# A mixture-of-experts block: loads of expert weights and slot rows cut to packets of 2 KB, slot transposes with fp32r operands

## The chip, the core and the metric

The kernel runs on one core of one Trainium2 chip. The core has five engines that run side by side: TensorE (PE; its weight load is shown as PEld), VectorE (DVE), ScalarE (ACT), GpSimd (POOL) and SyncE (SP), and 16 DMA engines that they feed through queues. The metric is the time of one execution on the device in microseconds (us); lower is better.

## What is computed

```python
# x: [4, 512, 512], all in float32; E=32 experts, K=4 of them per token, CAP=256 slots each
flat = bi_wkv(x, side, side, w, u, cond).reshape(2048, 512)   # forward and backward decayed sums
scores = sigmoid(flat @ gate_w.T)
topk_idx, topk_w = route_tokens(scores, bias_corr)            # 4 of 8 groups, then 4 experts
pos = position of each choice within its expert, in token order
xe[e, pos] = flat[token]                                      # choices with pos >= CAP are dropped
h  = relu(xe @ up_w.T) ** 2                                   # per expert, 512 -> 256
ye = h @ down_w.T                                             # 256 -> 512
routed[token] = sum over its kept choices of topk_w * ye[e, pos]
shared = relu(flat @ shared_up.T) ** 2 @ shared_down.T        # 512 -> 1024 -> 512
out = x + routed + shared
```

## The kernel before

Three stages follow one another, and the change touches the last.

**Stage one** (to about 300 us) goes through the four batches of 512 tokens: the decayed sums on DVE and ACT, the transposed result `fT`, its split into a rounded part and a rest (`flat_hi`, `flat_lo`, both fp32r, so that three fp32r matmuls stand for one float32 matmul), the shared expert, the routing, and for each 128 tokens and each of the 4 choices an indirect DMA from POOL (L1109) that writes the token's row of 560 numbers (512 values, 32 weights, 16 times the token's number) to its slot in the DRAM array `slot_rows`. Late in it SP loads the weights of the first four experts (L311, L312).

**Between the stages** POOL adds the shared expert's output of the last batch to `out_rows` with four accumulating DMAs of 256 KB (L1089, from `y`). The same four tiles `y` take the experts' results, so ACT's first result (L693) waits for these adds.

**Stage three** is a loop over the 32 experts. Ahead of it lie the loads of SP: the slot rows of an expert (L319, then L327: 256 rows of 2240 bytes, as 128 partitions with 4480 bytes each, into one of four places `xe`), its up weights (L311, then L324) and its down weights (L312, then L329), each 128 partitions with 4096 bytes, into one of four places `raw`. A place is loaded anew as soon as it has been read, so the loads run about three experts ahead.

For one expert TensorE does 8 transposes of slot rows (L439, `xe` against the identity matrix `ident`), 24 matmuls of 256 columns (up), and 12 of 512 columns (down), the last of them for the expert before. ACT and DVE split weights, transposed rows and hidden values into two fp32r parts (L654 and L1018, L659 and L1023, L666 and L1048, L1032 and L1034). ACT scales the results by the slot's weight and writes them to `y` (L693), and POOL adds them to the output with two indirect accumulating DMAs of 128 slots each (L1133), called scatters here. A slot without a token has an index out of bounds, and nothing is added for it.

What sets the order around the scatters:

```python
    pl.wait_ge(s_sc[1 - x], 32 * ((e + 1) // 2))   # add_result(e): both scatters of expert e-1 have landed
    dve.wait_ge(s_sc[u % 2], ...)                  # xt_low(e): those of expert e-4 have landed
    act.wait_ge(s_sc[u % 2], ...)                  # results(e): those of expert e-2 have landed
```

Two experts' scatters may meet in one output row, so those of one expert begin only when those of the expert before have landed. That is a chain of 32 links: two issues on POOL, the landing, the next two issues. DVE may work on four experts and ACT on two before they wait for it.

The places `fT` of stage one and `xe` of stage three share one stretch of memory, the float32 tile `flat_or_gathered`. In the rows below L336, L337 and L338 are the three matmuls of a product.

Of the kernel before, what the change touches and what calls it, by code (L numbers as in the profile page):

```python
# [6 lines left out]
FP = mybir.dt.float32  # L7
FR = mybir.dt.float32r
# [7 lines left out]
B, T, C = 4, 512, 512  # L16
# [5 lines left out]
CAP = 256  # L22
SCALE = 2.5
P = 128
NC = C // P
# [3 lines left out]
NS = CAP // P  # L29
ROW = C + E + 16  # L30
KLIM = 30.0
ZW = 1024
ZREP = 5
NZ = E * CAP * ROW // (P * ZW * ZREP)
EXP_KLIM = 10686474581524.463
RAW = 4


def adaln_moe_kernel(nc, xT, kT, xrow, cond, wdec, ubon, gateT, bias, upT, downT, supT, sdownT, out):
# [3 lines left out]
    with ctx:  # L43
        def sb(name, shape, dt=FP):
            return ctx.enter_context(nc.sbuf_tensor(name, shape, dt))
# [15 lines left out]
        db = work[:, 16, :]  # L61
        raw = work[:, 0:16, :].rearrange("p (s n) t -> p s (n t)", s=RAW)

        pool = sb("flat_or_gathered", [P, RAW * NS * ROW])
        fT = pool[:, 0:2 * NC * T].rearrange("p (b c t) -> p b c t", b=2, c=NC)
        xe = pool[:, :].rearrange("p (s h r) -> p s h r", s=RAW, h=NS)

        parts = [sb(f"parts{n}", [P, 2, NC * T], FR) for n in (0, 1)]
        flat_hi = [x[:, 0, :].rearrange("p (c t) -> p c t", c=NC) for x in parts]
# [40 lines left out]
        tfd = sb("tf_decay", [P, B])  # L110
        tfi = sb("tf_scale", [P, B])
        ident = sb("ident", [P, P])
        lower = sb("before", [P, P], F16)
        ones = sb("ones", [P, P], F16)
        iota = sb("iota", [P, E])
# [155 lines left out]
        @block.sync  # L271
        def _(sp):
            def load_tile(n):
                b, c = divmod(n, NC)
                if n >= 3:
                    sp.wait_ge(s_dv, n - 2)
                sp.dma_start(kt[n % 3], kT[c * P:(c + 1) * P, b, :]).then_inc(s_k[n % 3], 16)
                if n >= 3:
                    sp.wait_ge(s_flat, n - 2)
                sp.dma_start(er[n % 3], xT[c * P:(c + 1) * P, b, :]).then_inc(s_r[n % 3], 16)  # L280

            def load_stage(q):
                if q >= 4:
                    wait_low(sp, q - 4 if q < 6 else q - 2)
                src = supT[:, q, :] if q < NC else sdownT[:, 2 * (q - NC):2 * (q - NC) + 2, :].rearrange("p j c -> p (j c)")
                sp.dma_start(staging(q), src).then_inc(s_stage[q % 4], 16)

            sp.dma_start(rowt[:, 0, 0, 0:C], cond.rearrange("b t -> (b t)").partition_broadcast(P)).then_inc(s_cond, 16)
            sp.dma_start(kt[0], kT[0:P, 0, :]).then_inc(s_k[0], 16)
            sp.dma_start(wcol[:, :], wdec).then_inc(s_wdec, 16)  # L290
            sp.dma_start(ucol[:, :], ubon).then_inc(s_ubon, 16)
            sp.dma_start(er[0], xT[0:P, 0, :]).then_inc(s_r[0], 16)
            load_tile(1)
            for q in range(4):
                load_stage(q)
            load_tile(2)
            for s in range(B + 1):
                for c in range(NC):
                    n = NC * s + c + 3
                    for q in LOAD_AT.get(n - 3, ()):  # L300
                        load_stage(q)
                    if n < NT:
                        load_tile(n)
                    if n < NC - 1 + B:
                        b = n - NC + 1
                        sp.dma_start(out[b * T:(b + 1) * T, :].rearrange("(p j) c -> p (j c)", p=P),
                                     xrow[b * T:(b + 1) * T, :].rearrange("(p j) c -> p (j c)", p=P)).then_inc(s_base, 16)
                if s == B - 1:
                    sp.wait_ge(s_flat, NT)
                    for e in range(RAW):  # L310
                        sp.dma_start(raw[:, e, 0:UPW], upT[e]).then_inc(s_raw[e], 16)  # L311
                        sp.dma_start(raw[:, e, UPW:UPW + DNW], downT[e]).then_inc(s_raw[e], 16)  # L312

            sp.wait_ge(s_flo, NT)
            sp.wait_ge(s_full, row_use(B - 1, NI - 1) + 1)
            for x in (0, 1):
                sp.wait_ge(s_sent[x], 16 * NI * K * B // 2)
            for e in range(RAW):
                sp.dma_start(xe[:, e, :, :], rows[e * CAP:(e + 1) * CAP, :].rearrange("(p h) r -> p h r", h=NS)).then_inc(s_xg[e], 16)  # L319

            with sp.Fori(1, E // RAW) as i:
                for u in range(RAW):
                    sp.wait_ge(s_upl, i * RAW + (u - RAW + 1))
                    sp.dma_start(raw[:, u, 0:UPW], upT[bass.ds(i * RAW + u, 1)].rearrange("o p n -> (o p) n")).then_inc(s_raw[u], 16)  # L324
                    sp.wait_ge(s_tr, 2 * (i * RAW + (u - RAW + 1)))
                    sp.wait_ge(s_wx, i * RAW + (u - RAW + 1))
                    sp.dma_start(xe[:, u, :, :], rows[bass.ds((i * RAW + u) * CAP, CAP), :].rearrange("(p h) r -> p h r", h=NS)).then_inc(s_xg[u], 16)  # L327
                    sp.wait_ge(s_dnl, i * RAW + (u - RAW + 1))
                    sp.dma_start(raw[:, u, UPW:UPW + DNW], downT[bass.ds(i * RAW + u, 1)].rearrange("o p n -> (o p) n")).then_inc(s_raw[u], 16)  # L329


        @block.tensor
        def _(pe):
# [94 lines left out]
            def turn_expert(e, i, u):  # L428

                pe.wait_ge(s_xg[u], (i + 1) * 16)  # L430
                if isinstance(e, int) and e == 0:
                    pe.wait_ge(s_spare, 1)
                for n in range(2):
                    wait(pe, s_thi, 2 * (e - 1) + n + 1)
                    wait(pe, s_tlo, 2 * (e - 1) + n + 1)
                    for c in (2 * n, 2 * n + 1):
                        for h in range(NS):
                            o = (c % 2) * CAP + h * P
                            ins = pe.transpose(tbank[n][:, o:o + P], xe[:, u, h, c * P:(c + 1) * P], ident[:, :])  # L439
                    ins.then_inc(s_tr, 1)  # L440

            def expert_weights(u, dn):
# [319 lines left out]
        def _(dve):  # L762
            chain = [0]

            def link(ins):

                chain[0] += 1
                ins.then_inc(s_vec, 1)
                return chain[0]

            def tt(o, a, b_, op):
                return link(dve.tensor_tensor(o, a, b_, op))

            def after(n):
                dve.wait_ge(s_vec, n)
# [210 lines left out]
            def spare_slots():  # L986

                dve.wait_ge(s_count, 1)
                after(tt(spare[:, :].rearrange("p (e h) -> p e h", h=NS), slot[:, None, :].to_broadcast([P, E, NS]),
                         total[:, 0:E][:, :, None].to_broadcast([P, E, NS]), ALU.is_ge))  # L990
                dve.tensor_scalar(sparebits[:, :], spare[:, :], float(2 ** 30), None, ALU.mult).then_inc(s_spare, 1)
# [44 lines left out]
            def xt_low(e, i, u):  # L1036
# [3 lines left out]
                    dve.wait_ge(s_sc[u % 2], (2 * i + (u // 2 - 1)) * 32)  # L1040
                if isinstance(e, int) and e == 1:
                    dve.wait_ge(s_acc, NI * B)
                link(dve.tensor_copy(wx[:, u, :][:, :, None], xe[:, u, :, bass.ds(e + C, 1)]))  # L1043
                dve.tensor_tensor(token[:, u, :], xe[:, u, :, C + E].bitcast(I32), sparebits[:, bass.ds(e * NS, NS)],  # L1044
                                  ALU.bitwise_or).then_inc(s_wx, 1)
                for n in range(2):
# [128 lines left out]
```

## Time and profile before

| | us |
|---|---|
| median of 3 runs (566.89 to 568.40) | 567.28 |
| the profiled execution | 566.01 |
| its span, first to last instruction | 564.3 |

The profile is of one execution. In the list of the chain of work that ended last, a DMA's piece runs from its issue to its landing. In the view of the DMA queues over a stretch, q1 holds what SP issues, q10 what ACT issues and q0 what POOL issues; the last number is the time that the queue's packets took, as a share of the 16 engines' time in that stretch. TensorE's granted clock was 2.4 GHz, its higher level, in most of stage three.

### The profile page before, as it was taken

The numbers are of one execution on the slowest core, as the hardware profiler recorded it, in microseconds if no ns is written. First come the engines' busy times: TensorE is split into PE (matmuls) and PEld (weight loads), VectorE is DVE, ScalarE is ACT, GpSimd is POOL, SyncE is SP. The second block draws the span as 40 slices with busy tenths as digits, with TensorE's granted clock in tenths as the row PEclk, the third lists the DMA queues.
The fourth block names the chain that finished last, engine by engine and source line by source line (L and its number), as shares of the span: only waits on it lengthen the run. The fifth ranks groups of instructions, "written<-read, shape, count | busy, mean of one in ns | idle before, by whom it ended". The sixth has DMA issues, their size and how long they took to land. (4 is left out here: it accounts for less than half of the span.)

```text
span 564.3 us, 7864 instructions
## 1 busy us (share of the span) xinstructions
PE 437.7 (78%) x2365; PEld 362.4 (64%) x2365; DVE 401.0 (71%) x737; ACT 346.7 (61%) x528; POOL 196.4 (35%) x160
## 2 busy tenths in 40 slices
PE   0043793867799797989999998989798999989920
PEld 0022572645577565867887887979787989878810
DVE  5899689998899969984504666777566578656600
ACT  5655483765567584554444776878575888767610
POOL 1000000048501852056573134444434345434442
PEclk9997796997979898999999999999898999998975
DMA  7899763536611225017507987677687677783143
GB/s 245 333 341 403 302 258 154 222 117 205 121 40 38 83 61 75 2 45 287 77 14 234 318 263 238 230 240 234 209 251 226 213 245 254 260 234 44 12 62 50
DMA packets 41691, 102.04 MB, mean 181 GB/s; under 512 B 13541, under 2 KB 13669, under 8 KB 41600
## 3 DMA queue, kind: packets, MB, share of 16 engines
q1 hardware_dynamic: 20144, 68.96, 35.5%
q0 software_dynamic: 16640, 14.33, 13.9%
q10 hardware_dynamic: 4880, 18.43, 8.2%
q8 instruction: 12, 0.20, 0.1%
q14 instruction: 15, 0.12, 0.1%
HBM read 69.03 MB, written 61.87 MB: 232 GB/s over the span
## 5 line engine op out<-in xcount | busy, mean ns | idle before, releaser
L1133 POOL DMA_INDIRECT out_rows<-y,slot_token x64 | 102.1, 1595 | 147.5 <-ACT y L693 92.2
L1109 POOL DMA_INDIRECT slot_rows<-token_rows,slot_of_choice x64 | 76.3, 1193 | 88.1 <-issue 58.7
L336 PE MATMUL bank<-shared_down,h_hi 128*128 128x512 f32 x128 | 55.0, 429 | 21.4 <-DVE h_lo L864 19.6
L693 ACT ACTIVATE y<-bank,slot_weight 128x512 f32<-128x512 f32 x64 | 42.8, 687 | 42.5 <-DMA out_rows<-y,slot_token 24.1
L336 PE MATMUL bank<-parts,shared_up 128*128 128x512 f32 x128 | 53.4, 417 | 2.8 <-ACT token_rows L635 2.1
L1018 DVE TENSOR_TENSOR parts<-work,parts 128x1024 fp32r<-128x1024 f32 x32 | 39.1, 1223 | 21.4 <-ACT parts L654 21.2
L337 PE MATMUL bank<-shared_down,h_hi 128*128 128x512 f32 x128 | 53.0, 414 | 0.0
L338 PE MATMUL bank<-shared_down,h_lo 128*128 128x512 f32 x128 | 52.8, 413 | 0.0
L337 PE MATMUL bank<-parts,shared_up 128*128 128x512 f32 x128 | 52.0, 407 | 0.0
L338 PE MATMUL bank<-parts,shared_up 128*128 128x512 f32 x128 | 51.7, 404 | 0.0
L439 PE MATMUL bank<-ident,flat_or_gathered 128*128 128x128 f32 x256 | 37.2, 283 | 17.2 <-DVE h_hi L1048 10.0
L336 PE MATMUL bank<-parts,h_hi 128*128 128x512 f32 x128 | 50.4, 393 | 0.0
L337 PE MATMUL bank<-parts,h_hi 128*128 128x512 f32 x128 | 50.2, 392 | 0.0
L338 PE MATMUL bank<-parts,h_lo 128*128 128x512 f32 x128 | 49.9, 390 | 0.0
L439 PEld LDWEIGHTS bank<-ident,flat_or_gathered 128*128 128x128 f32 x256 | 29.3, 144 | 27.2 <-issue 24.6
L336 PEld LDWEIGHTS bank<-shared_down,h_hi 128*128 128x128 f32 x128 | 25.9, 202 | 32.0 <-DVE h_lo L864 24.3
L336 PE MATMUL bank<-parts,gate_hi 128*32 128x512 f32 x16 | 7.8, 486 | 48.7 <-DVE parts L859 48.7
L1100 POOL IOTA token_rows<- 128x64 int32 x4 | 4.9, 1224 | 110.0 <-DMA slot_rows<-zeros 110.0
L864 DVE TENSOR_TENSOR h_lo<-h_square,h_hi 128x512 fp32r<-128x512 f32 x32 | 21.9, 684 | 27.0 <-ACT h_hi L604 27.0
L1043 DVE COPY slot_weight<-flat_or_gathered 128x2 f32 (+1 forms) x32 | 5.4, 169 | 50.0 <-DMA out_rows<-y,slot_token 45.5
L336 PE MATMUL bank<-xt_odd,parts 128*128 128x256 f32 x128 | 38.8, 303 | 0.4 <-DVE h_lo L1048 0.4
L823 DVE TENSOR_TENSOR_SCAN work<-decay,work 128x512 f32<-128x512 f32 x32 | 39.0, 1219 | 0.0
(154 smaller groups left out, 1259.8 us busy)
## 6 DMA issues: line engine op xcount, KB each, us to landing
slot_rows<-zeros ACTq DMA_DIRECT2D x7, 2560.0 KB, 13.3
flat_or_gathered<-slot_rows SPq DMA_DIRECT2D x32, 560.0 KB, 5.5
work<-upT SPq DMA_DIRECT2D x32, 512.0 KB, 5.1
work<-downT SPq DMA_DIRECT2D x32, 512.0 KB, 3.3
work<-kT SPq DMA_DIRECT2D x16, 256.0 KB, 4.2
work<-xT SPq DMA_DIRECT2D x16, 256.0 KB, 3.6
out_rows<-y POOLq DMA_DIRECT2D x16, 256.0 KB, 6.9
y<-sdownT SPq DMA_DIRECT2D x4, 512.0 KB, 8.3
```

Of the source, the lines that this page charges most:

```text
L336: pe.matmul(dst, lhs[0], rhs[0], start=first, stop=False)
L337: pe.matmul(dst, lhs[0], rhs[1], start=False, stop=False)
L338: return pe.matmul(dst, lhs[1], rhs[0], start=False, stop=last)
L439: ins = pe.transpose(tbank[n][:, o:o + P], xe[:, u, h, c * P:(c + 1) * P], ident[:, :])
L693: act.activation(yb[:, 2 * (u % 2) + h, :], ybank[h][:, :], ACT.Copy, scale=wx[:, u, h:h + 1]).then_inc(s_y, 1)
L823: return link(dve.tensor_tensor_scan(x[:, ::-1], decay(n), x[:, ::-1], 0.0, ALU.mult, ALU.add))
L864: dve.tensor_tensor(hl[:, J % 3, :], hq[:, J % 2, :], hh[:, J % 3, :].bitcast(FP), ALU.subtract).then_inc(s_hl, 1)
L1018: dve.tensor_tensor(parts[u % 2][:, 1, 0:UPW], raw[:, u, 0:UPW], parts[u % 2][:, 0, 0:UPW].bitcast(FP), ALU.subtract).then_inc(s_upl, 1)
L1043: link(dve.tensor_copy(wx[:, u, :][:, :, None], xe[:, u, :, bass.ds(e + C, 1)]))
L1100: pl.iota(rowt[:, x, :, C + E:ROW].bitcast(I32), pattern=[[P, NI], [0, ROW - C - E]], base=b * T, channel_multiplier=1).then_inc(s_numbere ...
L1109: pl.indirect_dma_start(rows[:, :], bass.IndirectOffsetOnAxis(ap=place_of[:, b, i * K + k:i * K + k + 1], axis=0), rowt[:, x, i, :], None, ...
L1133: pl.indirect_dma_start(out[:, :], bass.IndirectOffsetOnAxis(ap=token[:, e % RAW, h:h + 1], axis=0), yb[:, 2 * x + h, :], None, compute_op ...
```

## The change

Every load of expert weights and of slot rows gets `max_dma_last_dim=2048`, which bounds the contiguous piece that one packet carries, in bytes. A partition's 4096 bytes of weights become two pieces of 2048. The 4480 bytes of slot rows become four pieces of 1120, as the built program shows (its copy reads 128 x 4 x 280 numbers where it read 128 x 1120). What is loaded, when, and by how many DMAs stays as it was.

The slot transposes take fp32r operands: `xe` becomes an fp32r tile, seen as float32 by the loads and by the reads of weights and token numbers, and the identity matrix gets an fp32r copy `ident_r`, made by one DVE copy of 128 x 128 in `spare_slots`, after the routing of the last batch. `fT` gets a tile of its own name at the same place in memory. The transposes of stage one (L345) keep float32. Nothing else moves: the instructions of each engine stand in the order in which they stood, with that one copy added on DVE.

```diff
+LOAD_PACKET = 2048
...
-        pool = sb("flat_or_gathered", [P, RAW * NS * ROW])
-        fT = pool[:, 0:2 * NC * T].rearrange("p (b c t) -> p b c t", b=2, c=NC)
-        xe = pool[:, :].rearrange("p (s h r) -> p s h r", s=RAW, h=NS)
+        with nc.sbuf_tensor("flat", [P, RAW * NS * ROW], FP) as flats:
+            fT = flats[:, 0:2 * NC * T].rearrange("p (b c t) -> p b c t", b=2, c=NC)
+        slots_in = sb("slot_rows_in", [P, RAW * NS * ROW], FR)
+        xe = slots_in[:, :].rearrange("p (s h r) -> p s h r", s=RAW, h=NS)
...
+        ident_r = sb("ident_for_slots", [P, P], FR)
...
                     for e in range(RAW):
-                        sp.dma_start(raw[:, e, 0:UPW], upT[e]).then_inc(s_raw[e], 16)
-                        sp.dma_start(raw[:, e, UPW:UPW + DNW], downT[e]).then_inc(s_raw[e], 16)
+                        sp.dma_start(raw[:, e, 0:UPW], upT[e], max_dma_last_dim=LOAD_PACKET).then_inc(s_raw[e], 16)
+                        sp.dma_start(raw[:, e, UPW:UPW + DNW], downT[e], max_dma_last_dim=LOAD_PACKET).then_inc(s_raw[e], 16)
...
-                sp.dma_start(xe[:, e, :, :], rows[e * CAP:(e + 1) * CAP, :].rearrange("(p h) r -> p h r", h=NS)).then_inc(s_xg[e], 16)
+                sp.dma_start(xe[:, e, :, :].bitcast(FP), rows[e * CAP:(e + 1) * CAP, :].rearrange("(p h) r -> p h r", h=NS), max_dma_last_dim=LOAD_PACKET).then_inc(s_xg[e], 16)
...
-                            ins = pe.transpose(tbank[n][:, o:o + P], xe[:, u, h, c * P:(c + 1) * P], ident[:, :])
+                            ins = pe.transpose(tbank[n][:, o:o + P].bitcast(FR), xe[:, u, h, c * P:(c + 1) * P], ident_r[:, :])
...
                 dve.wait_ge(s_count, 1)
+                link(dve.tensor_copy(ident_r[:, :], ident[:, :]))
```

The loads inside the loop (L324, L327, L329) get the same argument as the first ones, and L1043 reads its weights from `xe` seen as float32.

## Rows read from the trace of the kernel before

**Rows 1.** The page: PE's busy time, and the chain that ended last.
```profile
PE 437.7 (78%) x2365; PEld 362.4 (64%) x2365; DVE 401.0 (71%) x737; ACT 346.7 (61%) x528; POOL 196.4 (35%) x160
DMA 23%; PE 8%; issue 7%; POOL 3%; ACT 1%; DVE 1%; POOLq 0%; DVEq 0%; ACTq 0%
```
**Rows 2.** The chain that ended last, in order of time: start us, us, what.
```profile
378.19 2.72 DMA out_rows<-y,slot_token
...
383.64 4.22 DMA out_rows<-y,slot_token
...
388.73 0.77 POOL out_rows L1133
...
390.58 7.56 DMA out_rows<-y,slot_token
...
399.02 0.43 POOL out_rows L1133
...
406.32 7.53 DMA out_rows<-y,slot_token
...
547.03 5.18 DMA out_rows<-y,slot_token
```
**Rows 3.** Instructions in order of time: start, us, engine, line; in brackets the wait.
```profile
321.39 1.59 POOL L1133 DMA_INDIRECT out_rows<-y,slot_token  x1 [14.47 <-ACT y L693]
...
367.00 0.17 DVE L1043 COPY slot_weight<-flat_or_gathered 128x2 f32 x1 [0.69 <-DMA out_rows<-y,slot_token]
367.74 1.55 POOL L1133 DMA_INDIRECT out_rows<-y,slot_token  x1 [2.72 <-DVE slot_token L1044]
...
553.09 1.55 POOL L1133 DMA_INDIRECT out_rows<-y,slot_token  x1 [4.51 <-DMA out_rows<-y,slot_token]
```
**Rows 4.** DMA queues from 308.5 to 318 us: queue, packets, MB, share of 16 engines.
```profile
q0 software_dynamic: 543, 1.00, 57.1%
q1 hardware_dynamic: 474, 1.77, 49.7%
```
**Rows 5.** DMA queues from 369.9 to 372.4 us; q0 has no line there.
```profile
q1 hardware_dynamic: 168, 0.66, 90.4%
```
**Rows 6.** DMA queues from 46.8 to 48.6 us, where zeros go out in 4096-byte packets.
```profile
q10 hardware_dynamic: 183, 0.75, 101.0%
```
**Rows 7.** DMA queues from 116.5 to 120 us, one load of 128 x 2048 bytes.
```profile
q1 hardware_dynamic: 144, 0.26, 20.0%
```
**Rows 8.** DMA queues from 321.39 to 508.38 us, the loop while loads run.
```profile
q1 hardware_dynamic: 11161, 41.88, 64.4%
q0 software_dynamic: 7200, 2.56, 9.5%
...
flat_or_gathered<-slot_rows SPq DMA_DIRECT2D x25, 560.0 KB, 5.5
```
**Rows 9.** DMA queues from 406.32 to 414.7 us, one expert's scatters with loads beside them.
```profile
q0 software_dynamic: 288, 0.52, 35.0%
```
**Rows 10.** DMA queues from 547.03 to 553 us, one expert's scatters alone.
```profile
q0 software_dynamic: 288, 0.52, 65.9%
```
**Rows 11.** Chain and instructions in order of time, 303 to 320 us.
```profile
305.29 14.25 DMA out_rows<-y
```
**Rows 12.** Instructions in order of time on PE and ACT, 316 to 320 us.
```profile
316.65 0.39 PE L338 MATMUL bank<-parts,h_lo 128*128 128x512 f32 x1
...
319.73 0.69 ACT L693 ACTIVATE y<-bank,slot_weight 128x512 f32<-128x512 f32 x1 [3.96 <-DMA out_rows<-y]
```
**Rows 13.** PE in order of time: eight transposes, matmuls of 256 columns, next transposes.
```profile
355.59 1.04 PE L439 MATMUL bank<-ident,flat_or_gathered 128*128 128x128 f32 x8
...
356.59 0.28 PE L337 MATMUL bank<-h_hi,parts 128*128 128x256 f32 x1
356.70 0.28 PE L338 MATMUL bank<-xt_odd,parts 128*128 128x256 f32 x1
...
362.08 1.04 PE L439 MATMUL bank<-ident,flat_or_gathered 128*128 128x128 f32 x8
```
**Rows 14.** DVE in order of time, 286 to 303 us.
```profile
291.52 0.69 DVE L864 TENSOR_TENSOR h_lo<-h_square,h_hi 128x512 fp32r<-128x512 f32 x1 [4.75 <-ACT h_hi L604]
```

More of the change, by code:

```diff
@@ L323, in _ @@
                     sp.wait_ge(s_upl, i * RAW + (u - RAW + 1))
-                    sp.dma_start(raw[:, u, 0:UPW], upT[bass.ds(i * RAW + u, 1)].rearrange("o p n -> (o p) n")).then_inc(s_raw[u], 16)
+                    sp.dma_start(raw[:, u, 0:UPW], upT[bass.ds(i * RAW + u, 1)].rearrange("o p n -> (o p) n"), max_dma_last_dim=LOAD_PACKET).then_inc(s_raw[u], 16)
                     sp.wait_ge(s_tr, 2 * (i * RAW + (u - RAW + 1)))
                     sp.wait_ge(s_wx, i * RAW + (u - RAW + 1))
-                    sp.dma_start(xe[:, u, :, :], rows[bass.ds((i * RAW + u) * CAP, CAP), :].rearrange("(p h) r -> p h r", h=NS)).then_inc(s_xg[u], 16)
+                    sp.dma_start(xe[:, u, :, :].bitcast(FP), rows[bass.ds((i * RAW + u) * CAP, CAP), :].rearrange("(p h) r -> p h r", h=NS), max_dma_last_dim=LOAD_PACKET).then_inc(s_xg[u], 16)
                     sp.wait_ge(s_dnl, i * RAW + (u - RAW + 1))
-                    sp.dma_start(raw[:, u, UPW:UPW + DNW], downT[bass.ds(i * RAW + u, 1)].rearrange("o p n -> (o p) n")).then_inc(s_raw[u], 16)
+                    sp.dma_start(raw[:, u, UPW:UPW + DNW], downT[bass.ds(i * RAW + u, 1)].rearrange("o p n -> (o p) n"), max_dma_last_dim=LOAD_PACKET).then_inc(s_raw[u], 16)
         @block.tensor
@@ L1042, in xt_low @@
                     dve.wait_ge(s_acc, NI * B)
-                link(dve.tensor_copy(wx[:, u, :][:, :, None], xe[:, u, :, bass.ds(e + C, 1)]))
+                link(dve.tensor_copy(wx[:, u, :][:, :, None], xe[:, u, :, bass.ds(e + C, 1)].bitcast(FP)))
                 dve.tensor_tensor(token[:, u, :], xe[:, u, :, C + E].bitcast(I32), sparebits[:, bass.ds(e * NS, NS)],
```

## Prediction

> **What bounds the kernel now.** I read the page first [rows 1]. TensorE is busy 78% of the span, and yet the chain that ended last holds only 8% of it; DMA pieces hold 23%. So the next view is that chain in order of time [rows 2]: nearly all of its DMA pieces are scatters, the accumulating writes of L1133. The reader should see the regular step there. A scatter issued at 383.64 lands 4.22 us later, at 387.86, and POOL's next issue starts at 388.73, 0.87 us after it. The second issue of a pair follows at 390.58, 1.85 us after the first. It lands at 398.14, and 0.88 us later comes 399.02. One link of the chain is therefore 2.72 us of fixed cost (0.87 + 1.85) plus one landing. Where the chain as printed runs over TensorE for a while, the same holds: the copy on DVE that waits for a landing starts at 367.00 and POOL's next issue at 367.74 [rows 3], the usual 0.74 us apart. TensorE isn't what releases POOL.
>
> From the first issue at 321.39 to the last pair at 553.09 [rows 3] there are 31 links in 231.70 us, 7.47 us each; less 2.72 that leaves 4.75 us for a mean landing. A TensorE step takes 362.08 - 355.59 = 6.49 us [rows 13]. TensorE has about 1 us of slack per expert, and the landings set the pace.
>
> What makes a landing long? The shortest is 2.72 us [rows 2]. A pair that carries 0.52 MB takes 5.18 us when it is alone [rows 2, 10] and 7.53 us with loads beside it [rows 2, 9]. The DMA view says how loads get in. From 308.5 to 318 us, with both queues full, q0 sends 543 packets and q1 474 [rows 4]: the engines take them about one for one. From 369.9 to 372.4 us, after the pair's first issue at 367.74 [rows 3], q0 sends nothing, while q1 sends 168 packets, 10 to 11 on each engine [rows 5]: a scatter first waits for load packets that are already queued in the engine, and then meets one load packet for each of its own.
>
> **The excess that loads cause.** From 321.39 to 508.38 us, 187 us and 25 links, loads run. Less 25 x 2.72 that is 119.0 us of landings. Without loads they would be 25 x 2.72 = 68.0, and 12.1 for the data: 2.56 MB of q0 [rows 8] at (5.18 - 2.72) / 0.52 = 4.73 us per MB. The excess is 119.0 - 80.1 = 38.9 us. That is what smaller load packets can act on.
>
> **Price of a packet.** 4096 bytes: 1.01 x 16 x 1.8 us / 183 = 159 ns [rows 6]. 2048 bytes: 0.20 x 16 x 3.5 us / 128 = 87 ns [rows 7] (16 of the 144 are tiny). A line through both gives 172 ns for 4480 bytes and 54 ns for 1120; no row has this size, so the bounds are 54 ns and the 87 ns of the next larger packet. I take 54, since the two measured sizes lie so near to bytes over one rate.
>
> **Smaller load packets, the gain.** A scatter's packet meets 87 or 54 ns in place of 159 or 172, about 0.48 of it as an expert's loads are mixed. The same holds for the wait ahead if the engine's queue holds a number of packets. Not all of the excess is packet time: in rows 5 a packet costs 0.904 x 16 x 2.5 us / 168 = 215 ns where 165 would be the mean price, so a quarter is stalls that no packet size removes. Gain: 38.9 x 0.75 x 0.52 = 15.2 us.
>
> **What it costs.** Per expert and engine, 16 weight packets become 32: 16 x (2 x 87 - 159) = 0.24 us; 8 packets of slot rows become 32: 8 x (4 x 54 - 172) = 0.35 us. On today's 0.644 x 187 / 25 = 4.8 us [rows 8] that is 12% more. The loads themselves are early by some three experts (a slot load lands in 5.5 us [rows 8], three links are 22), so their own length hides behind the ring of four places. But 12% more load time stands in the scatters' way: 0.12 x (38.9 - 15.2) = 2.8 us back. Net for the loop: -12.4 us.
>
> **The start of the loop.** The shared expert's adds take from 305.29 to 319.54 [rows 11], and ACT's first result waits for them until 319.73 [rows 12]. In 9.5 us about 30 load packets per engine stand between the adds' own [rows 4]; at 0.497 x 9.5 = 4.7 us of engine time they would take half, -2.4 us, and the 2.7 us or so ahead of their first packet lose some 1.3. That ends at about 316. What is late next is TensorE: its last matmul for that result starts at 316.65 [rows 12], the first half of the result about 1.4 us before it (six matmuls). So ACT starts near 316.1: -3.6 us.
>
> **Transposes in fp32r.** Eight now start 0.11 us apart ((1.04 - 0.28) / 7), and fp32r matmuls of 256 columns 0.11 to 0.12 us [rows 13], so an fp32r one of 128 columns lies between half of that and today's: a step shortens by 0 to 0.4 us. I take 0.4, and cost its gain at nothing, since the landing releases POOL and TensorE waits. The mean link would be 7.47 - 12.4 / 25 = 6.97, still above 6.49. If the landings fell by far more, the 0.4 us would be worth up to 10 us over 25 links. The added DVE copy of 128 x 128 is shorter than the 0.69 us of a 128 x 512 operation, and DVE idles 4.75 us at a time in that stretch [rows 14]: nothing.
>
> **Sum.** 566.01 - 12.4 - 3.6 = 550.0 for an execution like the profiled one; the median lies 1.27 above that one, so 551.3, and I say **551**.
>
> **Rivals.**
> - Weaker: the wait ahead is bounded in bytes, not packets, as 10 or 11 packets of 4 KB can't tell. Then only the one-for-one meeting gets cheaper: -2.4 at the start; in the loop 1250 data packets are 78 per engine, and with a part of the 25 x 16 small ones some 75 x 0.1 = 7.5 us at best, less 2.8: -4.7. Time 567.3 - 7.1 = 560. For it: nothing in the rows speaks against it.
> - Stronger: the stalls shrink too, as shorter packets free the engines sooner: 38.9 x 0.52 = 20.2, less 2.2, with 3.6 at the start and some help from shorter transposes where a link falls under 6.49: 567.3 - 24 = 543.
> - No effect: the engine serves a load's packets as a group, so cutting them changes nothing but 12% more work, which stays hidden: 568. Rows 4 speak against it. The Trainium skill (DMA: Bandwidth & Descriptors, "Queues, rings and completion order") has an engine drain a packet of several descriptors from one queue before it turns to the next. By that rule the cut pieces would travel in one group and nothing would be gained; the near equal counts of rows 4 disagree for packets of this size.
> - Slower: the DMA engines become the bound. Their work per expert is 4.8 + 0.6 + 0.095 x 187 / 25 = 0.7, in all 6.1 us of 7.47. If a 1120-byte packet costs over 54 + 1.37 / 32 = 97 ns, more than one of 2048 bytes, for instance by its odd start in DRAM, loads set the pace. At 130 ns the work is 8.5 us, 25 links gain 1.1 us each: 567.3 + 27 = 594. Against it: the two sizes measured scale with bytes. TensorE would end slower only if a transpose cost 0.12 us more than now.
>
> **How the numbers follow.** Forecast 551: 0.47. Weaker, 560: 0.20. Stronger, 543: 0.12. No effect, 568: 0.09. DMA bound, 594: 0.09. A slower transpose: 0.03. A measurement of this kernel can tell about 0.3%, 1.7 us, from no change. Faster by more takes in the first three, 0.79; within 0.3%: 0.09; slower: 0.12. The range 541 to 565 holds the first three cases with their bounds (87 ns for a 1120-byte packet adds 32 x 0.033 = 1.1 us of hidden work per expert, which as 20% more load time puts 5 us back: 556). Nothing else is taken in.
>
> **What would show it.** In the profile after: the pair that lands in 7.53 us with loads should land in about 6.3, and one with no data near 3; the links should average just under 7 us; POOL's next issue should still come 0.87 us after each landing; ACT's first L693 near 316; a q1 packet of slot rows near 54 ns; TensorE's step near 6.1 us where nothing holds it. The prediction is wrong if a stretch without q0 packets behind a backlog stays as long as before, if loads land so late that TensorE waits for slot rows or weights, or if TensorE and no longer the landings release POOL.

## The result, and the profile after

| | before | after |
|---|---|---|
| median of 20 runs each, us | 566.44 (563.18 to 568.40) | 562.50 (558.76 to 566.67) |
| ratio, 95% interval | | 0.9937 (0.9915 to 0.9959) |
| profiled execution, us | 566.01 | 559.19 |

The change gains 0.63%, some 3.6 us. (The ratios here are those on record for runs taken side by side, and differ a little from those of the medians, here 0.9930.) The forecast was 551 us, with a range that ended at 541 and 565; the median lies in that range, but 15 us of gain were promised and under 4 came. That is a wrong prediction: its direction holds, its size doesn't, by a factor of four.

The page of the kernel after, with the lines that answer to [rows 1]:

```profile
PE 432.8 (78%) x2365; PEld 359.4 (64%) x2365; DVE 400.8 (72%) x738; ACT 347.2 (62%) x528; POOL 194.8 (35%) x160
DVE 26%; PE 26%; DMA 24%; issue 13%; ACT 5%; POOL 3%; SPq 1%; POOLq 0%; DVEq 0%; ACTq 0%
```

In this kernel the list of the chain reaches back into stage one, where that of before [rows 2] ends at 305.29 us; that is where the shares of DVE and PE come from. The scatters' share of the chain is as large as before, 20% to 21%. The chain in order of time (start us, us, what), three links of the loop, to be held against [rows 2]:

```profile
385.25 6.55 DMA out_rows<-y,slot_token
391.91 0.69 ACT y L696
392.68 0.43 POOL out_rows L1137
...
394.53 2.72 DMA out_rows<-y,slot_token
...
398.12 1.55 POOL out_rows L1137
...
399.98 7.29 DMA out_rows<-y,slot_token
```

The pair that carries 0.52 MB next to loads lands in 7.29 us. It was 7.53 [rows 2], and 6.3 was forecast. The pair without data still lands in 2.72, and the next issue still comes 0.87 us later (394.53 + 2.72 = 397.25, then 398.12). The mean link takes 7.39 us (229.13 / 31); it was 7.47, and just under 7 was forecast.

Instructions in order of time on POOL and ACT, after: the shared expert's adds, the first results, the first and the last pair of scatters. L1093, L696 and L1137 are the lines L1089, L693 and L1133 of before.

```profile
301.33 3.67 POOL L1093 DMA_DIRECT2D out_rows<-y  x4 [4.76 <-ACT y L619]
315.37 0.69 ACT L696 ACTIVATE y<-bank,slot_weight 128x512 f32<-128x512 f32 x1
316.34 0.69 ACT L696 ACTIVATE y<-bank,slot_weight 128x512 f32<-128x512 f32 x1 [0.27 <-PE bank L341]
317.04 1.59 POOL L1137 DMA_INDIRECT out_rows<-y,slot_token  x1 [12.05 <-ACT y L696]
...
546.17 1.55 POOL L1137 DMA_INDIRECT out_rows<-y,slot_token  x1 [4.51 <-DMA out_rows<-y,slot_token]
```

Three stretches make up the 6.82 us between the two profiled executions (what follows the last pair is 0.1 us longer). In the kernel before, the adds were issued at 303.25, the first scatter at 321.39 and the last pair at 553.09 [rows 3].

- Up to the adds: 303.25 - 301.33 = 1.92 us. Every kernel below has its adds between 301.15 and 303.35, cut loads or not, so this is no gain of the change.
- From the adds to the first scatter: 18.14 us became 15.71, so 2.43 us. The forecast was 3.6.
- From the first to the last pair: 231.70 us became 229.13, so 2.57 us. The forecast was 12.4.

The DMA queues show why the start gains and the loop hardly does (queue, packets, MB, share of the 16 engines). First the start: 307 to 312 us, when adds and loads are both under way, and 301 to 302, when nearly all packets are pieces of slot rows:

```profile
q0 software_dynamic: 365, 0.66, 72.1%
q1 hardware_dynamic: 368, 0.55, 35.7%
...
q1 hardware_dynamic: 346, 0.39, 106.2%
```

Near equal counts over microseconds can't by themselves tell packet by packet from group by group: [rows 4] holds only some 30 packets of each queue for each engine. The start does tell. From 306 to 306.5 us, half a microsecond after q0's first packet at 305.55:

```profile
q0 software_dynamic: 28, 0.06, 71.2%
q1 hardware_dynamic: 35, 0.06, 35.3%
```

Each engine has sent about two packets from each queue here. The two queues still alternate by one packet or two, 365 to 368 over the 5 us, and q0 now has 72% of the engines, not 57% [rows 4]. That part works as foreseen. A packet of 1120 bytes costs 1.062 x 16 x 1 us / 346 = 49 ns; 54 was forecast. The Trainium skill (DMA: Bandwidth & Descriptors, "Queues, rings and completion order") has an engine drain a packet of some 9 to 17 descriptors before it turns to the next queue. By that rule, with a packet of the profile for a descriptor, an engine would have stayed with q0 for nine of the adds' packets, and at 0.721 x 16 x 5 us / 365 = 158 ns each that is 1.4 us; the half microsecond above disagrees with it for such DMAs.

Now the loop. The first fence is the kernel before from 406.5 to 409.5 us, behind the pair issued at 404.46; the second is the kernel after from 400.2 to 403.2, behind the same expert's pair issued at 398.12. In both stretches q0 has no line at all.

```profile
q1 hardware_dynamic: 154, 0.59, 78.5%
```
```profile
q1 hardware_dynamic: 529, 0.73, 91.7%
```

The scatter waits 3 us while the engines send load data. That was 154 packets, 10 for each engine; now it is 529, 33 for each engine. The wait is as long. **The packets ahead of a scatter grew more than threefold; the data ahead of it and the wait didn't shrink.**

Over all of the loop, for each of the first 25 pairs: with no load about, a pair's first packet comes 2.12 us after its first issue. So the wait ahead is counted from there to the pair's first packet, and the packets' stretch from the first to the end of the last one. The last row is the time from there to the issue of the next pair.

| 25 pairs, while loads run | before | after |
|---|---|---|
| waits ahead, sum | 34.9 us | 36.5 us |
| load packets ahead, mean for each engine | 6.6 | 21.7 |
| load data ahead, mean for each engine | 26 KB | 28 KB |
| stretches of the pairs' own packets, sum | 65.1 us | 60.3 us |
| from the last packet to the next pair's issue, sum | 34.0 us | 35.1 us |

With 25 x 2.12 = 53.0 us these rows make up the 187.0 and 184.9 us of the 25 links. The last one is 1.2 to 1.7 us in every link but one (2.3 us), so the landings set the pace in both kernels.

Without loads the stretches would sum to about 25 x 2.14 + 12.1 = 65.6 us (2.14 us for a pair without data, 12.1 for the data as in the prediction) and the waits to nothing. Waits and stretches together are 100.0 us before and 96.8 after. How much of the excess is wait and how much is meeting can't be read off the two sums: up to 1.85 us of a wait runs beside the issue of the pair's second scatter, and a wait of the second scatter lies inside the stretch. What they do show is that the stretches fell by 4.8 us and the waits didn't fall.

### The profile page after: what moved, and what is told of

It reads as the page before. It is cut to its first block, busy times and chain, and to the rows that moved or that the text cites. A ratio compares the mean times of both kernels' runs of the same rounds, so it can differ in the third digit from the quotient of the medians.

```text
span 557.5 us, 7865 instructions
## 1 busy us (share of the span) xinstructions
PE 432.8 (78%) x2365; PEld 359.4 (64%) x2365; DVE 400.8 (72%) x738; ACT 347.2 (62%) x528; POOL 194.8 (35%) x160
## 4 chain that ended last, share of the span: by engine, by line
DVE 26%; PE 26%; DMA 24%; issue 13%; ACT 5%; POOL 3%; SPq 1%; POOLq 0%; DVEq 0%; ACTq 0%
DMA out_rows<-y,slot_token 20%; PE bank L339 8%; PE bank L341 8%; PE bank L340 8%; DVE work L826 5%; DMA work<-kT 4%; POOL out_rows L1137 3%; DVE work L823 2%; DVE work L847 2%; DVE h_lo L867 2%; DVE work L839 2%; DVE work L830 2%; PE bank L442 2%; DVE work L775 1%; ACT y L696 1%
## 5 line engine op out<-in xcount | busy, mean ns | idle before, releaser
L1137 POOL DMA_INDIRECT out_rows<-y,slot_token x64 | 101.1, 1580 | 143.4 <-ACT y L696 86.5
L696 ACT ACTIVATE y<-bank,slot_weight 128x512 f32<-128x512 f32 x64 | 43.1, 687 | 38.4 <-DMA out_rows<-y,slot_token 23.2
L339 PE MATMUL bank<-parts,shared_up 128*128 128x512 f32 x128 | 53.1, 415 | 2.9 <-ACT token_rows L638 2.2
L340 PE MATMUL bank<-parts,shared_up 128*128 128x512 f32 x128 | 51.6, 403 | 0.0
L1022 DVE TENSOR_TENSOR parts<-work,parts 128x1024 fp32r<-128x1024 f32 x32 | 39.1, 1223 | 17.2 <-ACT parts L657 17.1
L341 PE MATMUL bank<-parts,shared_up 128*128 128x512 f32 x128 | 50.8, 397 | 0.0
L442 PEld LDWEIGHTS bank<-ident_for_slots,slot_rows_in 128*128 128x128 f32 x256 | 25.5, 140 | 24.9 <-issue 22.3
L442 PE MATMUL bank<-ident_for_slots,slot_rows_in 128*128 128x128 f32 x256 | 28.8, 246 | 16.0 <-DVE h_hi L1052 9.2
L1047 DVE COPY slot_weight<-slot_rows_in 128x2 f32 (+1 forms) x32 | 5.4, 168 | 48.2 <-DMA out_rows<-y,slot_token 43.5
L1027 DVE TENSOR_TENSOR parts<-work,parts 128x1024 fp32r<-128x1024 f32 x32 | 39.0, 1218 | 0.1
```

The costliest lines, as they stand in the source:

```text
L339: pe.matmul(dst, lhs[0], rhs[0], start=first, stop=False)
L340: pe.matmul(dst, lhs[0], rhs[1], start=False, stop=False)
L341: return pe.matmul(dst, lhs[1], rhs[0], start=False, stop=last)
L442: ins = pe.transpose(tbank[n][:, o:o + P].bitcast(FR), xe[:, u, h, c * P:(c + 1) * P], ident_r[:, :])
L696: act.activation(yb[:, 2 * (u % 2) + h, :], ybank[h][:, :], ACT.Copy, scale=wx[:, u, h:h + 1]).then_inc(s_y, 1)
L1022: dve.tensor_tensor(parts[u % 2][:, 1, 0:UPW], raw[:, u, 0:UPW], parts[u % 2][:, 0, 0:UPW].bitcast(FP), ALU.subtract).then_inc(s_upl, 1)
```

## The experiments

### One part of the change alone

**Packets only:** the loads as in the change, the transposes as before.

> Only the cut of the loads to packets of 2 KB; the transposes keep float32. Theory A (the packets give all of the small gain, about half of it where the shared expert's adds meet the loads, the rest where scatter rows meet them in the loop): as the changed kernel, 562.5 us, ratio 0.993. Rival B (the gain is the shorter fp32r transposes): 566.4 us, ratio 1.000. Under A the pair of scatters in the loop still waits as long for its first packet as before (about 1.4 us in the mean over 25 links).

Measured: 561.35 us beside 565.26, ratio 0.9935 (0.9897 to 0.9974). The packets are all of the gain. Waits ahead sum to 40.2 us here, stretches to 57.8: again the waits didn't shrink. (The loads are those of the kernel after, so its 36.5 and 60.3 also tell how far one profile's sums lie from another's.)

**Transposes only:**

```diff
-pe.transpose(tbank[n][:, o:o + P], xe[...], ident[:, :])
+pe.transpose(tbank[n][:, o:o + P].bitcast(FR), xe[...], ident_r[:, :])
```

> Only the fp32r transposes; all loads keep their packets of 4096 and 4480 bytes. Theory A (hidden, since a landing releases POOL in the loop): 566.4 us, ratio 0.998 to 1.002. Rival B (TensorE's step holds some links, and 0.25 us less per step shows there): 562 to 564, ratio 0.992 to 0.996.

Measured: 568.30 us beside 565.26, ratio 1.0044 (1.0008 to 1.0080). Neither theory had a loss. The transposes do get shorter: 37.2 us in sum before, 28.8 after, 0.26 us for an expert. Lines by group of before and of after (busy us, mean ns, idle before):

```profile
L439 PE MATMUL bank<-ident,flat_or_gathered 128*128 128x128 f32 x256 | 37.2, 283 | 17.2 <-DVE h_hi L1048 10.0 <-DVE xt L1048 7.1
```
```profile
L442 PE MATMUL bank<-ident_for_slots,slot_rows_in 128*128 128x128 f32 x256 | 28.8, 246 | 16.0 <-DVE h_hi L1052 9.2 <-DVE xt L1052 5.6
```

TensorE's clock differs too. Stretches of 2 us from the issue of the adds on (start:end, us, PE busy, granted clock, DMA share, GB/s), first the kernel after, then the one with packets only:

```profile
303.33:305.33 2.00, 0.81 (x8) 1.00 0.99 316
305.33:307.33 2.00, 2.00 (x13) 0.60 1.08 260
307.33:309.33 2.00, 2.00 (x13) 0.55 1.13 270
309.33:311.33 2.00, 2.00 (x21) 1.00 1.08 231
```
```profile
303.99:305.99 2.00, 0.90 (x7) 1.00 0.96 319
305.99:307.99 2.00, 2.00 (x19) 1.00 1.09 260
307.99:309.99 2.00, 2.00 (x20) 1.00 1.10 263
```

In the same place the first falls to 1.2 GHz for most of 4 us and does 26 matmuls where the second does 39 at 2.4 GHz. The kernels with packets of 512 and 1024 bytes, which have these transposes as well, fall there too. The transposes-only kernel doesn't fall there, although TensorE is busy for the same 0.81 us of the 2 us ahead of it (304.54 to 306.54); it does so in the loop, with a granted clock of 0.57 from 342 to 346 us and 0.50 from 400.5 to 407.3. Its mean clock between the first and the last pair is 0.94, where before and after have 0.96. So the fall goes with the shorter transposes in these profiles, but that longer idle times bring it about isn't shown, as no run holds the clock fixed.

Nor is the clock shown to be the loss. Of the 2.7 us by which this loop is longer than before (234.39 to 231.70), 2.5 lie in the stretches of the pairs' packets: over 25 pairs waits 34.9 us, stretches 67.6, from last packet to next issue 34.4 (34.9, 65.1 and 34.0 before). A slower TensorE doesn't hold up the next pair here; at most it moves the time at which loads meet the scatters. The cause of the 0.44% stays open.

### Where the gain sits

**Start only:** packets of 2 KB for the loads of experts 0 to 7, and none of them for the rest.

```diff
+            for u in range(RAW):
+                load_expert(RAW + u, 1, u, max_dma_last_dim=LOAD_PACKET)
-            with sp.Fori(1, E // RAW) as i:
+            with sp.Fori(2, E // RAW) as i:
+                for u in range(RAW):
+                    load_expert(i * RAW + u, i, u)
```

> Packets of 2 KB only for the first four experts' loads and for those of experts 4 to 7; experts 8 to 31 keep packets of 4096 and 4480 bytes, and the transposes keep float32. The loads of experts 4 to 7 are those that meet the shared expert's adds. Theory A (the adds' shorter phase, 2.2 to 2.4 us, is most of the gain, and the loop gives 1 to 2 us more): 564.1, ratio 0.995 to 0.997. Rival B (the gain comes from the loop): 566.4, ratio 0.999 to 1.001. Rival C (all of it at the start): as packets everywhere, 0.993.

Measured: 560.08 us beside 566.28, ratio 0.9914 (0.9878 to 0.9949): rival C's side, about all of the gain.

**Later loads only:** the complement, experts 8 to 31.

> The other half of the start-only kernel: the loads of experts 8 to 31 are cut to packets of 2 KB, those of experts 0 to 7 keep 4096 and 4480 bytes, and the transposes keep float32. Theory C (all of the gain lies where the shared expert's adds meet the loads, and the loop gives nothing): ratio 0.997 to 1.003, and from the first of the adds' issues to the first scatter 18 us as before, not 15.4 to 16.1. Theory A (the loop gives 1 to 2 us): 0.996 to 0.998. The prediction's reading (waits in the loop go by number of packets): 554, ratio 0.978.

Measured: 563.90 us beside 566.13, ratio 0.9964 (0.9934 to 0.9994). POOL in order of time, first the start-only kernel, then the later-loads kernel:

```profile
302.52 3.67 POOL L1095 DMA_DIRECT2D out_rows<-y  x4 [4.76 <-ACT y L622]
318.60 1.59 POOL L1139 DMA_INDIRECT out_rows<-y,slot_token  x1 [12.41 <-ACT y L699]
```
```profile
302.32 3.68 POOL L1095 DMA_DIRECT2D out_rows<-y  x4 [4.76 <-ACT y L622]
321.02 1.59 POOL L1139 DMA_INDIRECT out_rows<-y,slot_token  x1 [15.02 <-ACT y L699]
```

From the adds to the first scatter it takes 16.08 us where the early loads are cut and 18.70 where they aren't. This number hardly scatters: 18.14, 18.44 and 18.70 in the three kernels whose early loads are whole and meet the adds, 15.41 to 16.08 in all that cut them. (With whole loads that are held back, in the first paced kernel below, it is 14.21: moving them away is worth more than cutting them.) So the start is worth 2.1 to 3.3 us, and it has most of the gain. The loop is another matter: first to last pair took 231.70 us before, 234.39 with transposes only, 228.63 in the start-only kernel whose loop loads are nearly all whole; and 229.13, 231.01 and 229.26 where they are cut. One profile of each can't tell these apart: the start-only kernel's stretches sum to 58.6 us, less than in the changed one, with most of its loop loads whole. The later-loads kernel's interval says that the loop gives between 0.1% and 0.7%, theory A's size though theory C isn't excluded; 2.2% was forecast. The two halves add up to 1.2% where the packets alone gave 0.65%, which the three intervals allow, so the split is known only roughly.

### What a scatter waits for

**The wait measured by itself.** A kernel of a few lines, with a part for each packet size and each kind of adding DMA:

```diff
+for e in range(8):
+    sp.dma_start(places[:, e, :], upT[e], max_dma_last_dim=PACKETS[part // 2])
+    if e == 1: sp.sem_inc(s_issued, 1)      # POOL issues its adding DMA now
```

> Only a copy of x to the output and eight small parts; all the rest of the computation is left out, so its time says nothing. In each part SP issues eight loads of 512 KB (256 KB for each DMA engine), and after the second of them POOL issues one accumulating DMA of 128 rows of 2048 bytes, plain in the first, third, fifth and seventh part, indirect in the others. Packets of the loads: 4096 bytes in parts 1 and 2, 2048 in 3 and 4, 1024 in 5 and 6, 512 in 7 and 8. Measured: load data and packets per engine between the time at which the adding DMA is ready (2.1 us after its issue) and its first packet. Prediction's reading (a number of packets is held): about 12 packets in every part, so 48, 24, 12 and 6 KB. Rival S (a bounded amount of data is held): about 50 KB in every part, 12, 25, 50 and 100 packets. Rival O (all loads issued before go first): some 150 to 200 KB in every part, over 7 us.

A plain adding DMA is ready sooner than an indirect one. The shared expert's adds of the first three batches, with no loads about, are issued in the kernel before at 147.25, 210.54 and 268.43 us and send their first packet at 148.78, 212.06 and 269.95, 1.52 us later; for the indirect pairs it is 2.12. The expectation had 2.1 for both. The DMA queue q1 from there to the first packet, parts 1 to 8 in order: 18.58 to 22.02 us, 35.0 to 38.46, 48.63 to 52.0, 65.17 to 68.77, 79.76 to 83.08, 97.43 to 100.8, 112.92 to 115.89 and 132.3 to 134.57.

```profile
q1 hardware_dynamic: 273, 0.99, 91.3%
...
q1 hardware_dynamic: 313, 1.11, 95.7%
...
q1 hardware_dynamic: 463, 0.90, 86.7%
...
q1 hardware_dynamic: 566, 1.08, 92.7%
...
q1 hardware_dynamic: 805, 0.80, 82.3%
...
q1 hardware_dynamic: 978, 0.97, 93.8%
...
q1 hardware_dynamic: 1499, 0.76, 90.6%
...
q1 hardware_dynamic: 878, 0.44, 72.9%
```

For the plain DMA (every other line, from the first) the wait is 3.4, 3.4, 3.3 and 3.0 us, with 17, 29, 50 and 94 packets and 62, 56, 50 and 48 KB for each engine. For the indirect one it is 3.5, 3.6, 3.4 and 2.3 us, with 20, 35, 61 and 55 packets and 69, 68, 61 and 28 KB. Each engine had up to 256 KB of loads issued, so not all that was issued goes first, as rival O would have it. And packets a quarter the size don't shorten the wait: the prediction's reading is out. Nearest is rival S, a bounded amount of data, but these eight parts can't tell that from a wait of about a fixed time, since the loads keep the engines nearly full and data and time go together; from 4096 to 1024 bytes the time stays within 0.3 us while the data falls by a tenth to a fifth. Whether the load data that passes was queued in the engines already, or the adding DMA's own packets come late to busy engines, stays open. No experiment here separates the two.

**Still smaller packets in the kernel itself.** `LOAD_PACKET = 512`, then 1024; the slot rows go in pieces of 448 and 896 bytes.

> The changed kernel with load packets of 512 bytes for the weights (8 for each partition) and 448 for the slot rows (10). By 27 ns for 512 bytes (the measured price of such packets in the kernel before) an expert's loads take 128 x 27 + 80 x 25 = 5.5 us of each engine where packets of 2048 and 1120 bytes take 4.3, without stalls. Theory T (the wait ahead goes by the load data that came first, whatever the packets): waits ahead grow by the quarter by which the loads take longer, 36 to 45 us over 25 links, the meeting of packets gives back some 4: 567 to 572 us. The prediction's reading (the wait goes by number of packets): waits shrink to a third, 545 us. Rival D (loads at 5.5 us plus stalls plus scatters are the bound): 575 to 590.

Measured: 565.48 us beside 566.60, ratio 0.9993 (0.9961 to 1.0025). Waits ahead sum to 43.0 us, with 71 packets and 32 KB ahead for each engine, and stretches to 55.6. Theory T has the waits (36 to 45 forecast) and the direction; the time lies below its 567.

> The changed kernel with packets of 1024 bytes for weights (4 for each partition) and 896 for slot rows (5). Theory T (waits ahead go by data and change little; what packets meet one for one gets cheaper, loads take some 4% longer than with 2048): 561 to 564. The prediction's reading (waits go by number of packets): half the remaining waits gone, 548. Rival D (the longer loads outweigh it): 565 or more.

Measured: 562.45 us beside 566.28, ratio 0.9945 (0.9918 to 0.9972). So sizes from 4096 by 2048 and 1024 to 512 bytes give 1, 0.9937, 0.9945 and 0.9993. With 1024 bytes the waits sum to 40.5 us and the stretches to 56.8. So by these profiles smaller packets shorten the stretches, where packets meet, and the waits grow from 34.9 to 43.0 us; at 512 bytes nothing is left of the gain. The growth as such is small beside what two profiles of the same loads differ by, 36.5 and 40.2.

**Less load data.** The kernel before, with weights left out:

```diff
-sp.dma_start(raw[:, u, 0:UPW], upT[...])
+sp.dma_start(raw[:, u, 0:8], upT[..., 0:8])
```

(and the same for the down weights.)

> The kernel before, with the weights of experts 4 to 31 left unloaded but for 8 numbers of each partition, so that these experts compute with the wrong weights; all waits and the loads of slot rows stay. An expert then loads 560 KB and not 1584. Theory T: waits ahead of the scatters fall from 34.9 to some 8 us over 25 links, and TensorE's step of 6.49 us becomes the bound of many links: ratio 0.96 to 0.97, 543 to 548 us. Rival U (loads do not make the landings long): 566.

Measured: 544.87 us beside 566.60, ratio 0.9605 (0.9546 to 0.9665), as theory T had it. Its queue q1 from 316.69 to 485.79 us, 25 links; and its last pair in the timeline of POOL:

```profile
q1 hardware_dynamic: 11069, 15.04, 31.1%
```
```profile
530.15 1.55 POOL L1133 DMA_INDIRECT out_rows<-y,slot_token  x1 [4.33 <-DMA out_rows<-y,slot_token]
```

q1 sends nearly as many packets as before, 11,069 to 11,161 [rows 8], but a third of the data. The loop takes 530.15 - 316.69 = 213.46 us and not 231.70, and the waits ahead sum to 14.2 us and not 34.9 (the stretches to 68.6). This is the prediction's reading of the excess confirmed, and its lever refuted: the loads do make the landings long, by their data or the time that it takes, and not by the number of their packets.

### Sending the loads at another time

If data ahead is the trouble, loads might come in behind the scatters. Three attempts, four kernels, all slower.

```diff
+                pl.sem_inc(s_paced, 1)      # add_result(e), behind its second issue
...
+                    sp.wait_ge(s_paced, i * RAW + (u - RAW + 1))
                     sp.wait_ge(s_upl, i * RAW + (u - RAW + 1))
```

> The kernel before, with one wait more on SP: the three loads of an expert in the loop are issued only when POOL has issued both scatters of the expert four before it (POOL counts that up right behind the second issue), so that they come into the DMA engines behind the scatters and not ahead of them. Theory T (a pair of scatters waits in the engines for all the load data that came in before it, 34.9 us in sum over 25 links, whatever the packets' size): the wait for the first packet goes to near 0, what is late next is TensorE with 6.49 us a step, so 25 x (7.47 - 6.6) = 22 us less: 542 to 552. Rival U (the wait is not for loads that came first but for the shared memory or for DMA descriptors): 566. Rival V (loads issued so late arrive after TensorE wants them): above 570.

> The changed kernel (packets of 2 KB, fp32r transposes) with the same wait on SP. Theory T: the wait ahead goes, and now the packets' size tells, because what is left is load packets met one for one; and the 0.25 us shorter step of TensorE shows, as it is the bound: 535 to 548, some 5 us below the paced kernel with large packets. Rival U: 562, as the changed kernel. Rival V (loads late, with their higher share of the DMA engines): above 566.

Measured: 621.77 us, ratio 1.1005 (1.0968 to 1.1043), and 619.84 us, ratio 1.0961 (1.0918 to 1.1005). That is on rival V's side, and TensorE does wait for slot rows as V has it, 73 us in sum in the first kernel. But V's reason isn't what sets the pace: from a pair's last packet to the next issue it is 34.2 us in sum over 25 pairs, as before. The landings grew: waits 44.8 us, stretches 104.6. The first kernel's timeline shows the flaw of the attempt:

```profile
398.59 2.54 POOL L1135 DMA_INDIRECT out_rows<-y,slot_token  x1 [3.92 <-DMA out_rows<-y,slot_token]
399.19 0.33 SPq L326 DMA_DIRECT2D work<-upT  x1
399.85 0.33 SPq L329 DMA_DIRECT2D flat_or_gathered<-slot_rows  x1
...
400.28 0.38 SPq L331 DMA_DIRECT2D work<-downT  x1
...
401.44 1.55 POOL L1135 DMA_INDIRECT out_rows<-y,slot_token  x1 [0.30 <-issue]
```

POOL's count stands behind the second issue in the program, and yet SP goes on 0.6 us after the first one and 2.2 us ahead of the second. So POOL's queue runs ahead of its DMA work: the first of these counts stands at 317.5 us, between the issues of its pair at 316.53 and 318.44; most later ones stand 0.4 us behind the first issue of their pair. All three loads came in just ahead of the second scatter or of both, and a pair's first packet waited up to 4.5 us.

The next kernel (on top of the changed one) releases the loads one expert earlier and holds them with a DMA of 16 bytes:

```diff
+sp.wait_ge(s_paced, e - 5 + 1)
+sp.dma_start(spot[:, :], bias[0:4].partition_broadcast(1)).then_inc(s_spot, 16)
+sp.wait_ge(s_spot, 16 * (e - 5 + 1))
```

> The changed kernel, loads of an expert released by POOL's issue of the scatters of the expert five before it (one expert earlier than in the paced kernels so far), and then held for a further 2 us by a DMA of 16 bytes that SP issues and waits for, so that they come in behind both scatters and not 0.5 us ahead of them. Theory T: waits ahead fall below 15 us over 25 links; 540 to 555. Rival V (loads come late and TensorE waits for slot rows): above 566; then the time TensorE waits for slot rows is over 10 us in sum. Rival U: 562.

Measured: 613.08 us, ratio 1.0804 (1.0731 to 1.0877). The waits ahead of the pairs' first packets are gone, 0.1 us in sum. But the stretches of their packets grew from 60.3 to 144.4 us. TensorE waited 11 us for slot rows, just over rival V's mark of 10; from last packet to next issue it is 32.4 us in sum, so here too the landings set the pace. The timeline of one pair that carries no data, and the queues from its first packet to its last, from 384.4 to 385.2, to 388.34 and to 389.6 us:

```profile
382.29 1.55 POOL L1150 DMA_INDIRECT out_rows<-y,slot_token  x1 [6.69 <-ACT y L709]
...
384.14 1.57 POOL L1150 DMA_INDIRECT out_rows<-y,slot_token  x1 [0.30 <-issue]
384.18 0.38 SPq L334 DMA_DIRECT2D work<-upT  x1
```
```profile
q0 software_dynamic: 144, 0.00, 8.9%
...
q1 hardware_dynamic: 627, 0.92, 96.2%
...
q1 hardware_dynamic: 279, 0.42, 102.1%
q0 software_dynamic: 144, 0.00, 6.4%
```

The first scatter's 144 tiny packets are out before a load packet comes. The second scatter was issued at 384.14, 0.04 us ahead of the first load, and would be ready at 386.26. By then the engines were full of load data, and its first packet came at 388.34: a wait of 2.1 us. Over the 25 pairs the waits of the second scatters sum to some 50 us (up to 2.8 each); the stretches are 78.8 us over those without loads (144.4 - 65.6).

The last attempt holds the loads with two such DMAs in a row.

> The changed kernel with the loads of an expert held until POOL has handed over the scatters of the expert five before, and then for two 16-byte DMAs one after the other (some 1.4 us each), so that SP issues the loads about 3.1 us after the pair's first scatter and they come in behind both scatters. With one such DMA (the kernel before this one) the second scatter still came in behind the loads, and its pair's packets took 5.8 us. Theory T (a newly arriving DMA waits for what is queued, and what comes in behind it meets it one for one): pairs without data land as without loads, in about 2.7 us, pairs with data in 5 to 6.5; the loads have the 4.5 us until the next pair is ready; links near 6.8: 545 to 556 us. Rival V (the loads, always late, make TensorE wait for slot rows): 575 to 610, with the scatters' packets short all the same.

Measured: 590.23 us, ratio 1.0456 (1.0395 to 1.0517). Waits ahead sum to 51.3 us, stretches to 65.7. The time lies in rival V's range, but again it is 35.1 us in sum from last packet to next issue. The small DMAs got stuck behind other data themselves. The merged line below holds both: SP issued the first at 404.55 and the second some 4.5 us later, and went on at 411.98, 7.4 us after the first and just ahead of the next pair. 3.1 us after a pair's first issue was meant.

```profile
404.55 4.79 SPq L331 DMA_DIRECT2D spot<-bias  x2
...
411.98 0.41 SPq L335 DMA_DIRECT2D work<-upT  x1
...
413.73 1.56 POOL L1151 DMA_INDIRECT out_rows<-y,slot_token  x1 [6.12 <-DMA out_rows<-y,slot_token]
```

None of the four sets the loads truly behind both scatters, so whether that would pay wasn't settled. What they do show is that a bad place of the loads in time costs tens of microseconds here, and their packet size is worth a few.

## Why the prediction was wrong

**What bounds the kernel: held.** The links of the loop are a fixed 2.72 us and a landing, before and after; the next pair follows the last packet by 1.2 to 1.7 us in all but one of 25 links.

**The loads cause the excess of 38.9 us: held.** With a third of the load data the loop is 18.2 us shorter.

**Price of a packet: held.** 49 ns for 1120 bytes, 54 forecast.

**One load packet met for each scatter packet: held**, though the counts of [rows 4] alone didn't show it; the half microsecond at the start of the adds does.

**"The same holds for the wait ahead if the engine's queue holds a number of packets": this is the step that failed.** It was written as a condition and then counted as a fact. The 10 or 11 packets in [rows 5] were all of one size, so they couldn't tell packets from kilobytes; the text said so itself under the weaker rival, and gave that rival only 0.20. The table above shows 7 packets becoming 22 with the data ahead no smaller, and the kernel for the wait alone shows 17 to 94 packets in 3.4 to 3.0 us. So the factor 0.52 could act only on the meeting of packets, and not on 38.9 x 0.75 = 29 us. In place of the gain term of 15.2 us the stretches gave 4.8, and waits and stretches together 3.2.

**The loads' 12% more engine time: oversized.** For each MB of q1, before: 0.644 x 186.99 / 41.88 = 2.88 us [rows 8]. After, from 317.04 to 501.92 us:

```profile
q1 hardware_dynamic: 28607, 43.21, 69.6%
q0 software_dynamic: 7200, 2.56, 9.9%
```

0.696 x 184.88 / 43.21 = 2.98 us, 3.5% more. Of the term "2.8 us back" the two profiles show at most 1.6 (34.9 to 36.5 us of waits), within what two profiles differ by.

**The start, -3.6 us: -2.4 measured, by the same failed step.** Its -2.4 for the adds' own packets was near: the stretch in which q0 sends them fell by 2.1 us, from 11.4 to 9.3 (307.66 to 319.04, and 305.55 to 314.80). Its -1.3 for the wait ahead of their first packet was not: 4.41 us from issue to first packet before, 4.22 after. The step "what is late next is TensorE" held, with the first result at 315.37 us: ACT's second result waits for the bank and no longer for a DMA.

**Transposes at nothing: nearly.** No gain, as foreseen; but alone they cost 0.44%, which wasn't thought of and whose cause is open. The range of a step's shortening was 0 to 0.4 us, and it is 0.26.

**The rivals.** The weaker one had what the other lacked, a wait that doesn't go by the number of packets (it says bytes; a fixed time would do as well), and its 560 us came nearest to 562.5. Even it gave the loop 4.7 us. No landing got slower for want of DMA time, so the fourth never came near.

## What to carry to other kernels

Where a latency-bound DMA shares the engines with bulk loads, look at what stands ahead of it in kilobytes or in time, not in packets. Cutting the loads into smaller packets speeds up only what happens packet against packet: it pays for a long train of packets that meets a long train of loads, and not for a short transfer whose time is the wait behind loads. When a count could be of packets, of bytes or of time, and all the packets have one size, the profile hasn't decided; take the readings as cases of like weight, or measure the wait in a kernel of its own first.

## What the runs showed of the hardware

- In the kernel for the wait alone, a DMA of POOL that became ready while the engines were full of another queue's loads sent its first packet 2.3 to 3.6 us later. In that time 28 to 69 KB of loads passed on each engine, in 17 packets or in 94. Where the adds met the loads in the kernel after, the queues alternated by one packet or two (28 to 35 in half a microsecond on 16 engines).
- The second scatter of a pair can wait though the first didn't. Of two scatters 1.85 us apart with loads coming in between them, the second waited 2.1 us, though it carried no data and was issued 0.04 us ahead of the first load.
- With no loads about, a plain adding DMA of POOL sent its first packet 1.52 us after its issue, an indirect one 2.12 us.
- POOL's semaphore count that follows an indirect DMA in the program came about 1 us before that DMA was issued (317.5 and 318.44 us). It can't be used to mark the issue.
- Eight fp32r slot transposes were 0.26 us shorter for an expert than float32 ones. With cut loads, kernels with them had TensorE at 1.2 GHz for most of 4 us at the start of the loop, where the one with float32 transposes kept 2.4; in the one with the transposes alone the loop's mean granted clock was 0.94 where it was 0.96 before.
